# Attention in tiles of 512 tokens, one head pair a step, written out without loops

## The chip, the core and the metric

One core of a Trainium2 chip runs the whole program. The metric is the device time of one execution in microseconds (us), the median of several. A profile of one execution gives, for each engine, the start and length of every instruction. TensorE (PE) multiplies matrices, and its weight loads are listed apart as PEld; VectorE (DVE), ScalarE (ACT) and GpSimd (POOL) work element by element; SyncE (SP) issues most of the transfers.

## What is computed

```
x = x + xattn(layernorm(x), ctx)        # x: 4 x 2048 x 512, ctx: 4 x 128 x 512, 16 heads of 64
    q = x @ Wq + bq;  k = ctx @ Wk + bk;  v = ctx @ Wv + bv
    a = softmax(q k^T / 8, masked keys = -inf);  out = (a v) @ Wo + bo
x = x + ffn(layernorm(x))               # r = sigmoid(xr @ W_r^T), k = relu(xk @ W_k^T)^2
    xr, xk = mixes of x and x one token earlier;  out = r * (k @ W_v^T)
```

All of it is fp32. Each large product is made of three products of a split operand (a high part and the small rest of each factor, `split_passes`: high x high, low x high, high x low), so a "low" part (`x_l`, `q_l`, `e_l`, `o_l`) has to be computed for each operand before its product can end.

## The kernel before

Three parts run one after the other. Part 1 loads and splits weights and makes the keys and values of the four batches. Part 2 is the attention, in 32 tiles of 256 tokens (8 for each batch), and the change is there. Part 3 is the feed-forward layer, in 16 tiles of 512 tokens.

In part 2 a step `step(T, b, ...)` of each engine works on one tile T and goes through its 8 head pairs p. Every engine has its own program in a fixed order, and semaphores tie them together. For one pair TensorE does, in this order: `scores` of (T, p) into `psc` (four terms, two heads of 64 rows each, L580), `query` of (T+1, p) into `pq` (four chunks of three split products, L45 to L47), `output` of the tile before, (T-1, p), into `py` (two blocks of 128 tokens), `guard` of (T+1, p-1) into `pg` (a product whose maxima over the keys keep the exponentials in range, L558) and `values` of (T, p-1) into `px`. All but `output` and the transposes have 256 columns (the tokens); `output` has 512 (the model width).

What a pair passes through: `scores`; two exponentials on ScalarE, one kept whole and one rounded (`exponentials`, L701, L702); their difference on GpSimd (`e_lo`, L774); `values`, which also gives the sums; the inverse of the sums on ScalarE (`sum_inverse_seed`: two Ln, L708 and L709, one Exp, L712); the division on VectorE (`divide`, five operations, L857 to L866); the split of the result (`o_hi` on ScalarE, `o_lo` on GpSimd); `output`, one tile later; a copy (`y_copy`) and the residual sum on GpSimd. Beside this run `q_hi`/`q_lo`, `maxima` on VectorE (L848), the transposed maxima (`max_transpose`, `max_hi`, and a transfer `max_row` within the on-chip memory, which the last term of `scores` reads), and for each tile its normalisation and the transposes and split of x (`transposes` L538, `x_hi`, `x_lo`). The exponentials `e32`, `e_h`, `e_l`, the results `o32`, the sums' inverse `inv0` and the bank `px` are there twice, so that ScalarE and VectorE may be two pairs behind. `pq`, `pg` and `psc` are there once.

The tiles run in hardware loops (`Fori`): two tiles in the body of an inner loop, and around it an outer loop over the batches.

Of the kernel before, what the change touches and what calls it, by code (L numbers as in the profile page):

```python
# [23 lines left out]
P = 128  # L24
# [3 lines left out]
DC = D // P  # L28
PAIRS = HEADS // 2
TOK = 256  # L30
# [5 lines left out]
TPB3 = S // N3  # L36
SCALE = float(DH) ** -0.5
# [12 lines left out]
def norm_stages(nc, t):  # L50

    xa, xn, xa_in, xt_done = t["xa"], t["xn"], t["xa_in"], t["xt_done"]
# [4 lines left out]
    mv = small[:, 6:8, :]  # L57
    ve, y0, ya, rstd, nmr = (small[:, i, :] for i in range(8, 13))

    def statistics(dve, n):  # L60
        dve.wait_ge(xa_in, 16 * n + 16)
        for j in range(TT):
            nc.vector.bn_stats(st[:, j, :], xa[:, j, :]).then_inc(stats, 1)
        dve.drain()
# [11 lines left out]
    def rstd_newton(dve, n):  # L76
        dve.wait_ge(ln_y0, 2 * n + 2)
        dve.wait_ge(xn_ready, TT * n)
# [10 lines left out]
    def normalise(act, n, j):  # L89
        if j == 0:  # L90
            act.wait_ge(rstd_ready, n + 1)
            act.wait_ge(xt_done, 2 * n)
        nc.scalar.activation(xn[:, j, :], xa[:, j, :], ACT.Identity, bias=nmr[:, j:j + 1],
                             scale=rstd[:, j:j + 1]).then_inc(xn_ready, 1)
# [4 lines left out]
def part1(nc, t, d):  # L99

    with ExitStack() as ctx:
# [23 lines left out]
        of_batch = sb("of_batch", [P, 3, B])  # L125
# [28 lines left out]
        with nc.Block() as block:  # L154
            @block.sync
            def _(sp):
# [20 lines left out]
                sp.wait_ge(t["xn_ready"], TT)  # L177
                sp.dma_start(t["xa"], x_t[1]).then_inc(t["xa_in"], 16)
# [64 lines left out]
            def _(dve):  # L243
# [15 lines left out]
                chained(nc.vector.tensor_reduce(mcol[:, :], diag[:, :, :], axis=AX.X, op=ALU.add))  # L259
                chained(nc.vector.tensor_scalar(first[:, :], best[:, :], ramp_col[:, 0:1], None, ALU.is_equal))  # L260
# [18 lines left out]

                chained(nc.vector.tensor_scalar(t["mask_bias"][:, :], mcol[:, :], 1.0, BIG, ALU.subtract, ALU.mult))  # L280
# [65 lines left out]
def part2(nc, t, d):  # L346

    with ExitStack() as ctx:
# [8 lines left out]

        def in_wraw(name, third, shape):
            return nc.alloc_sbuf_tensor_at(name, shape, F32R, offset=t["wraw_at"] + third * 4 * DC * D)
# [3 lines left out]

        kg = in_wraw("kg", 0, [P, PAIRS, 2, KEYS])
        pick = sb("pick", [P, PAIRS // 2, KEYS], F32R)


        v1_h = sb("v1_h", [P, PAIRS, 2, P], F32R)
        vz_l = sb("vz_l", [P, PAIRS, 2, P], F32R)
        ident = t["ident"]  # L370
        xa, xn, xa_in, xn_ready, xt_done = t["xa"], t["xn"], t["xa_in"], t["xn_ready"], t["xt_done"]
# [5 lines left out]
        lnz, inv0, res0, ninv = sb("lnz", [P, TOK]), sb("inv0", [P, 2, TOK]), sb("res0", [P, TOK]), sb("ninv", [P, TOK])  # L377
        o32 = sb("o32", [P, 2, TOK])
        o_h, o_l = sb("o_h", [P, PAIRS, TOK], F32R), sb("o_l", [P, PAIRS, TOK], F32R)
        nmax, nmax_t = sb("nmax", [P, TT, HEADS]), sb("nmax_t", [P, 2, TOK], F32R)  # L380
        xr = sb("xr", [P, TT, D])
        stage = sb("stage", [P, 2, 512])
        mb = t["small"][:, 13, :]
# [7 lines left out]
        mb_in, next_in = [sem("mb_in0"), sem("mb_in1")], sem("next_in")  # L391
        kg_in, k_in, v_in = ([sem(f"{n}{i}") for i in range(2)] for n in ("kg_in", "k_in", "v_in"))
        pick_set, kg_set, v_set = sem("pick_set"), sem("kg_set"), sem("v_set")
        xr_in, m_in, x1_out = sem("xr_in"), sem("m_in"), sem("x1_out")
# [6 lines left out]
        y_mm, y_read, x1_done = sem("y_mm"), sem("y_read"), sem("x1_done")  # L401

        AHEAD = 2
# [4 lines left out]
        def steps(eng, step):  # L408

            step(0, 0, 0, first=True, opens=True)  # L410
            with eng.Fori(0, B - 1) as b:
                with eng.Fori(0, (TPB - 2) // 2) as i:
                    step(b * TPB + i * 2 + 1, b, 1)
                    step(b * TPB + i * 2 + 2, b, 0)
                step(b * TPB + (TPB - 1), b, 1, switch=True)
                step(b * TPB + TPB, b + 1, 0, opens=True)
            with eng.Fori(0, (TPB - 4) // 2) as i:
                step(i * 2 + (B - 1) * TPB + 1, B - 1, 1)
                step(i * 2 + (B - 1) * TPB + 2, B - 1, 0)
            step(TILES - 3, B - 1, 1, third_next=False)  # L420
            step(TILES - 2, B - 1, 0, third_next=False, after_next=False)
            step(TILES - 1, B - 1, 1, third_next=False, after_next=False, next_tile=False)

        def behind(T, p, lag, first):

            if p >= lag:
                return [(T, p - lag)]
            return [] if first else [(T - 1, PAIRS + p - lag)]

        KG, KK, VV = 2, 2, 4  # L430
        HALF = [slice(0, PAIRS // 2), slice(PAIRS // 2, PAIRS)]

        with nc.Block() as block:
            @block.sync
            def _(sp):
# [19 lines left out]
                def load_x(n, to, s):  # L455
                    sp.dma_start(to[:, :, :], x_t[n]).then_inc(s, 16)

                def max_row(n, half):
                    sp.wait_ge(maxt_done, 2 * n + half + 1)
                    sp.dma_start(nmax_t[DH:DH + PAIRS, half, :].bitcast(F32),  # L460
                                 nmax_t[0:PAIRS, half, :].bitcast(F32)).then_inc(m_in, 16)

                sp.dma_start(mb[:, 0:1], t["mask_bias"][:, 0:1]).then_inc(mb_in[0], 16)
                for half in range(2):
                    load_kg(0, half)
                for half in range(2):
                    load_k(0, half)
                for half in range(2):
                    load_v(0, half)
                sp.wait_ge(xn_ready, 2 * TT)  # L470
                load_x(2, xa, xa_in)
                max_row(0, 0)

                def store(R):
                    sp.wait_ge(x1_done, TT * R + TT + ONE)
                    sp.dma_start(x1_t[R], xr[:, :, :]).then_inc(x1_out, 16)

                def step(T, b, odd, switch=False, opens=False, third_next=True, after_next=True, next_tile=True, first=False):
                    if opens:
                        sp.wait_ge(exp_done, PAIRS * T + AHEAD)  # L480
                        sp.dma_start(mb[:, 1:2], t["mask_bias"][:, bass.ts(b, 1)]).then_inc(mb_in[1], 16)
                    if switch:
                        sp.wait_ge(g_mm, PAIRS * T + PAIRS // 2)
                        load_kg(b + 1, 0)
                    if not first:
                        sp.wait_ge(x1_out, T * 16)
                        load_x(T - 1, xr, xr_in)
                    max_row(T, 1)
                    if switch:
                        sp.wait_ge(g_mm, PAIRS * T + PAIRS)  # L490
                        load_kg(b + 1, 1)
                    if third_next:
                        sp.wait_ge(xn_ready, TT * T + 3 * TT)
                        load_x(T + 3, xa, xa_in)
                    if not next_tile:
                        sp.wait_ge(g_mm, PAIRS * TILES)
                        sp.wait_ge(q_mm, PAIRS * TILES)
                        sp.wait_ge(xt_done, 2 * TILES)
# [5 lines left out]
                    if switch:  # L504
                        sp.wait_ge(s_mm, PAIRS * T + PAIRS // 2)
                        load_k(b + 1, 0)
                        sp.dma_start(mb[:, 0:1], t["mask_bias"][:, bass.ts(b + 1, 1)]).then_inc(mb_in[0], 16)
                        sp.wait_ge(pv_mm, PAIRS * T + PAIRS // 2 + AHEAD)
                        load_v(b + 1, 0)
                    if next_tile:  # L510
                        max_row(T + 1, 0)
                    if switch:
                        sp.wait_ge(s_mm, PAIRS * T + PAIRS)
                        load_k(b + 1, 1)
                    if not first:
                        store(T - 1)
                    if switch:
                        sp.wait_ge(pv_mm, PAIRS * T + PAIRS + AHEAD)
                        load_v(b + 1, 1)

                steps(sp, step)
                sp.wait_ge(x1_out, TILES * 16)
                load_x(TILES - 1, xr, xr_in)
                for j in range(TT):
                    sp.wait_ge(x1_done, TT * (TILES - 1) + j + 1 + ONE)
                    sp.dma_start(x1_t[TILES - 1][:, j, :], xr[:, j, :]).then_inc(x1_out, 16)
                sp.wait_ge(x1_out, TILES * 16 + 32)
# [3 lines left out]
            def _(pe):  # L531
                def transposes(n, k, bank=pg):
                    if k == 0:
                        pe.wait_ge(xn_ready, TT * n + TT)
                    for c in (2 * k, 2 * k + 1):
                        for j in range(TT):
                            at = (c % 2) * TOK + j * P
# [754 lines left out]
```

## Time and profile before

| | us |
|---|---|
| median of 3 runs | 1995.92 |
| lowest and highest run | 1991.91, 1996.17 |
| the profiled execution, its own time | 1994.53 |
| its span, first to last instruction | 1992.7 |
| mean granted TensorE clock | 0.985 of 2.4 GHz |
| busy: PE, PEld, DVE, ACT, POOL | 1885.4, 1600.2, 1495.4, 1262.8, 965.7 |

Matmuls are pipelined, and the length of one is modelled and longer than the distance to the next, so "PE busy" doesn't tell how full TensorE is; the distance between the starts of two products does. The profile's time goes by the one execution, 1.4 us under the median.

### The profile page before, as it was taken

To read this page: it belongs to the slowest core of one execution; us is meant where nothing else is said; L and a number is where in the kernel's file an instruction comes from. 1 tells how busy PE (TensorE), PEld (TensorE's weight loads), DVE (VectorE), ACT (ScalarE), POOL (GpSimd) and SP (SyncE) were. 2 spreads that over 40 slices of the span, in tenths; PEclk is the share of its full clock that TensorE was granted. 3 is DMA by queue.
4 is the path that set the end of the run, shared out by engine and by line. 5 is a ranking of instruction groups with operands and counts; after the bars stand their busy time and mean duration, and the time that the engine had idled before them with its cause. 6 is when DMAs were issued, how large, how long until landed. Compare 5 with 4: busy or idle time off the path is not lost. (4 is left out here: it accounts for less than half of the span.)

```text
span 1992.7 us, 36909 instructions
## 1 busy us (share of the span) xinstructions
PE 1885.4 (95%) x11920; PEld 1600.2 (80%) x11920; DVE 1495.4 (75%) x2870; ACT 1262.8 (63%) x2665; POOL 965.7 (48%) x830
## 2 busy tenths in 40 slices
PE   7789999999999999999999999998799999999999
PEld 6678888887888887888888888887688787887877
DVE  5577778876787787777887778767787786877865
ACT  4367777776777776777777777766544454454542
POOL 3245656565656565565656565656233333333322
PEclk9799999999999999999999999999899999999999
DMA  8501001121011022110113111004112112121111
GB/s 281 182 23 44 32 32 53 60 69 35 33 53 42 32 76 66 38 38 32 42 54 86 33 44 43 32 23 143 59 43 85 42 59 68 42 84 42 43 43 43
DMA packets 90001, 118.30 MB, mean 59 GB/s; under 512 B 25248, under 2 KB 38432, under 8 KB 89888
## 3 DMA queue, kind: packets, MB, share of 16 engines
q1 hardware_dynamic: 85280, 108.50, 16.7%
q10 hardware_dynamic: 4608, 8.39, 1.1%
q8 instruction: 60, 0.98, 0.2%
q14 instruction: 53, 0.43, 0.1%
HBM read 74.40 MB, written 41.94 MB: 58 GB/s over the span
## 5 line engine op out<-in xcount | busy, mean ns | idle before, releaser
L774 POOL TENSOR_TENSOR e_l<-e,e_h 128x512 fp32r<-128x512 f32 x256 | 336.1, 1313 | 457.3 <-ACT e_h L702 457.2
L45 PE MATMUL pq<-x_h,wq_h 128*128 128x256 f32 x1024 | 314.6, 307 | 49.6 <-DVE q_l L843 47.8
L46 PE MATMUL pq<-x_l,wq_h 128*128 128x256 f32 x1024 | 292.8, 286 | 0.0
L47 PE MATMUL pq<-x_h,wq_l 128*128 128x256 f32 x1024 | 292.6, 286 | 0.0
L45 PEld LDWEIGHTS pq<-x_h,wq_h 128*128 128x128 f32 x1024 | 197.9, 193 | 79.2 <-DVE q_l L843 54.0
L708 ACT ACTIVATE lnz<-px 64x256 f32<-64x256 f32 x256 | 97.1, 379 | 230.7 <-PE px L47 226.0
L778 POOL TENSOR_TENSOR o_l<-o,o_h 128x256 fp32r<-128x256 f32 x256 | 192.4, 752 | 79.9 <-ACT o_h L716 79.9
L857 DVE TENSOR_TENSOR res<-px,inv 64x256 f32<-64x256 f32 x256 | 109.5, 428 | 161.1 <-ACT inv L712 153.8
L848 DVE TENSOR_REDUCE nmax<-pg 128x4 f32<-128x512 f32 x256 | 175.9, 687 | 68.8 <-PE pg L558 62.7
L45 PE MATMUL py<-wo_h,o_h 128*128 128x512 f32 x512 | 207.4, 405 | 0.0
L46 PE MATMUL py<-wo_l,o_h 128*128 128x512 f32 x512 | 202.7, 396 | 0.0
L47 PE MATMUL py<-wo_h,o_l 128*128 128x512 f32 x512 | 202.6, 396 | 0.0
L46 PEld LDWEIGHTS pq<-x_l,wq_h 128*128 128x128 f32 x1024 | 199.0, 194 | 1.3
L47 PEld LDWEIGHTS pq<-x_h,wq_l 128*128 128x128 f32 x1024 | 198.7, 194 | 0.0
L701 ACT ACTIVATE e<-psc,small 128x512 f32<-128x512 f32 x256 | 172.5, 674 | 30.6 <-PE psc L580 30.6
L861 DVE SCALAR_TENSOR_TENSOR ninv<-res,inv 128x256 f32<-128x256 f32 x256 | 178.1, 696 | 8.7
L702 ACT ACTIVATE e_h<-psc,small 128x512 fp32r<-128x512 f32 x256 | 173.9, 679 | 0.0
L686 ACT ACTIVATE q_h<-pq,bq_col 128x256 fp32r<-128x256 f32 x256 | 121.5, 475 | 82.0 <-PE pq L47 81.7
L843 DVE SCALAR_TENSOR_TENSOR q_l<-pq,bq_col,q_h 128x256 fp32r<-128x256 f32 x256 | 123.9, 484 | 41.2 <-ACT q_h L686 35.2
L45 PE MATMUL px<-e_h,v_h 128*128 128x256 f32 x512 | 145.3, 284 | 2.4 <-DVE o L866 2.1
L47 PE MATMUL px<-e_h,vz_l 128*128 128x256 f32 x512 | 143.8, 281 | 0.0
L46 PE MATMUL px<-e_l,v_h 128*128 128x256 f32 x512 | 143.7, 281 | 0.0
(180 smaller groups left out, 5164.8 us busy)
## 6 DMA issues: line engine op xcount, KB each, us to landing
rows<-in_x_dram SPq DMA_DIRECT2D x32, 512.0 KB, 3.6
xr<-in_x_dram SPq DMA_DIRECT2D x32, 512.0 KB, 3.6
x_scratch<-xr SPq DMA_DIRECT2D x31, 512.0 KB, 2.8
out_dram<-res SPq DMA_DIRECT2D x15, 1024.0 KB, 5.1
x<-x_scratch SPq DMA_DIRECT2D x12, 1024.0 KB, 7.6
rows<-x_scratch SPq DMA_DIRECT2D x4, 1024.0 KB, 7.0
wraw<-in_L_xattn_Wk_dram SPq DMA_DIRECT2D x2, 1024.0 KB, 9.1
wraw<-in_L_xattn_Wv_dram SPq DMA_DIRECT2D x2, 1024.0 KB, 7.4
```

Of the source, the lines that this page charges most:

```text
L45: nc.tensor.matmul(out, w_h, x_h, start=first, stop=False)
L46: nc.tensor.matmul(out, w_h, x_l, start=False, stop=False)
L47: return nc.tensor.matmul(out, w_l, x_h, start=False, stop=last)
L686: nc.scalar.activation(q_h[:, p, :], pq[:, 0:TOK], ACT.Identity, bias=t["bq_col"][:, p:p + 1]).then_inc(qh_done, 1)
L701: nc.scalar.activation(both(e32), psc[:, :, 0:TOK], ACT.Exp, bias=mb[:, col:col + 1], scale=SCALE)
L702: nc.scalar.activation(both(e_h), psc[:, :, 0:TOK], ACT.Exp, bias=mb[:, col:col + 1], scale=SCALE).then_inc(exp_done, 1)
L774: nc.gpsimd.tensor_tensor(e_l[:, p % 2, :], e32[:, p % 2, :], e_h[:, p % 2, :], ALU.subtract).then_inc(el_done, 1)
L778: nc.gpsimd.tensor_tensor(o_l[:, p, :], o32[:, p % 2, :], o_h[:, p, :], ALU.subtract).then_inc(ol_done, 1)
L843: nc.vector.scalar_tensor_tensor(q_l[:, p, :], pq[:, 0:TOK], t["bq_col"][:, p:p + 1], q_h[:, p, :], ALU.add, ALU.subtract).then_inc(ql_don ...
L848: nc.vector.tensor_reduce(nmax[:, :, 2 * p:2 * p + 2], pg[:, :].rearrange("p (j h k) -> p j h k", j=TT, h=2), axis=AX.X, op=ALU.max, negat ...
L857: nc.vector.tensor_tensor(res0[DH:P, :], px[p % 2][DH:P, 0:TOK], inv0[DH:P, p % 2, :], ALU.mult)
L861: nc.vector.scalar_tensor_tensor(ninv[:, :], res0[:, :], 2.0, inv0[:, p % 2, :], ALU.subtract, ALU.mult).then_inc(norm_step, 1)
```

## The change

Part 2 is written anew. A tile has 512 tokens (16 tiles, 4 for each batch), and a step `s` is one head pair of one tile: 128 steps, written out by a Python loop with no hardware loop and with constants in all waits. In step s TensorE does `scores(s)`, `query(s+3)`, every second step a `max_transpose` for two pairs, one `output`, `values(s)` and `guard(s+3)`. Queries are kept in a ring of four. An `output` is now one block of 128 tokens and four of the eight pairs (12 products), so a block's result comes in two halves, each added to the residual row by GpSimd; 8 such units for each tile run 5 steps late. `e32`, `e_h`, `e_l`, `o32`, `inv0`, `x_h`, `x_l` and the pair of banks `px` are there once; a bank `pq` or `py` holds 512 columns. `e_lo` is done a head at a time, and `values` waits for it in the middle. The split of x moves from GpSimd to VectorE (`x_lo`). In one step of each tile, p = 4, named `turn` in the code, the next tile's x is transposed, chunk by chunk, into `pg`, `pg`, `pq` and `py` between the other products, and the first `query` of that tile, in the next step, waits for all four chunks' `x_lo`. Part 1 normalises 512 tokens in place of 256. Part 3's outer loop is written out too; nothing else of it changes.

```diff
-TOK = 256
+TOK = 512
...
+GROUP = 2
+AHEAD = 3
+QRING = 4
+OUT_LAG = 5
...
-        nc.scalar.activation(xn[:, j, :], xa[:, j, :], ACT.Identity, bias=nmr[:, j:j + 1],
+        nc.scalar.activation(xa[:, j, :], xa[:, j, :], ACT.Identity, bias=nmr[:, j:j + 1],
...
-        x_h, x_l = in_wraw("x_h", 1, [P, 2, DC, TOK]), in_wraw("x_l", 2, [P, 2, DC, TOK])
-        q_h = sb("q_h", [P, PAIRS, TOK], F32R)
-        q_l = sb("q_l", [P, PAIRS, TOK], F32R)
-        e32, e_h, e_l = sb("e32", [P, 2, 512]), sb("e_h", [P, 2, 512], F32R), sb("e_l", [P, 2, 512], F32R)
...
+        x_h, x_l = in_wraw("x_h", 1, [P, DC, TOK]), in_wraw("x_l", 2, [P, DC, TOK])
+        q_h, q_l = sb("q_h", [P, QRING, TOK], F32R), sb("q_l", [P, QRING, TOK], F32R)
+        e32, e_h, e_l = sb("e32", [P, 2, TOK]), sb("e_h", [P, 2, TOK], F32R), sb("e_l", [P, 2, TOK], F32R)
...
-        pq, px, py = bank("pq"), [bank("px0"), bank("px1")], [bank("py0"), bank("py1")]
-        psc = ctx.enter_context(nc.psum_tensor("psc", [P, 2, 512], F32))
-        pg = bank("pg")
...
+        pq, py = bank("pq"), bank("py")
+        psc, px, pg = two_banks("psc"), two_banks("px"), two_banks("pg")
...
+        x_banks = [pg[:, 0, :], pg[:, 1, :], pq[:, :], py[:, :]]
...
+        def output_at(s):
+
+            i = s - OUT_LAG
+            return i if 0 <= i < UNITS - TT else None
+
+        def output_of(i):
+
+            return i // PAIRS, i % PAIRS // TT, i % TT
...
+                    for h in range(2):
+                        nc.tensor.matmul(px[:, h, :], v1_h[:, p, h, :], e_h[:, h, :], start=True, stop=False)
+                        nc.tensor.matmul(px[:, h, :], vz_l[:, p, h, :], e_h[:, h, :], start=False, stop=False)
+                        pe.wait_ge(el_done, 2 * s + h + 1)
+                        last = nc.tensor.matmul(px[:, h, :], v1_h[:, p, h, :], e_l[:, h, :], start=False, stop=True)
...
+                for s in range(-AHEAD, UNITS + OUT_LAG - TT):
+                    T, p = place(s)
+                    turn = p == PAIRS - AHEAD - 1 and 0 <= T < TILES - 1
...
+                    if 0 <= s < UNITS:
+                        scores(s)
+                    if s + AHEAD < UNITS:
+                        query(s + AHEAD)
+                    g = maxima_group(s)
+                    if g is not None:
+                        max_transpose(g)
+                    if turn:
+                        pe.wait_ge(max_done, s + AHEAD)
+                        transposes(T + 1, 0)
+                        transposes(T + 1, 1)
+                    i = output_at(s)
+                    if i is not None:
...
+                        output(i, py[:, :])
+                    if turn:
+                        pe.wait_ge(ql_done, s + AHEAD + 1)
+                        transposes(T + 1, 2)
+                    if 0 <= s < UNITS:
+                        values(s)
+                    if turn:
+                        if i is not None:
+                            pe.wait_ge(y_read, i + 1)
+                        transposes(T + 1, 3)
+                    if s + AHEAD < UNITS:
+                        if g is not None:
+                            pe.wait_ge(maxt_done, g + 1)
+                        if turn:
+                            pe.wait_ge(xl_done, DC * (T + 1) + 2)
+                        guard(s + AHEAD)
...
+                def e_lo(s):
+                    pool.wait_ge(exp_done, s + 1)
+                    for h in range(2):
+                        nc.gpsimd.tensor_tensor(e_l[:, h, :], e32[:, h, :], e_h[:, h, :], ALU.subtract).then_inc(el_done, 1)
...
+                    if 0 <= s + AHEAD - 1 < UNITS:
+                        maxima(s + AHEAD - 1)
+                    if 0 <= s - 1 < UNITS:
+                        divide(s - 1)
+                    if s + AHEAD < UNITS:
+                        q_lo(s + AHEAD)
+                    if turn:
+                        for c in range(3):
+                            x_lo(T + 1, c)
+                    if p == PAIRS - 1 and T + 2 < TILES:
+                        statistics(dve, T + 2)
+                    if p == 0 and 0 <= T < TILES - 1:
+                        rstd_newton(dve, T + 1)
+                    if turn:
+                        x_lo(T + 1, 3)
...
-            with eng.Fori(0, B - 1) as b:
+            for b in range(B - 1):
```

TensorE from one pair's guard to the next pair's scores, before (`pg` guard, `px` values, `psc` scores):

```order
L558 MATMUL pg<-kg,q_h 128x256 x2
L45 MATMUL px<-e_h,v_h 128x256
L46 MATMUL px<-e_l,v_h 128x256
L47 MATMUL px<-e_h,vz_l 128x256
L45 MATMUL px<-e_h,v_h 128x256
L46 MATMUL px<-e_l,v_h 128x256
L47 MATMUL px<-e_h,vz_l 128x256
L580 MATMUL psc<-q_h,k_h 128x256 x2
L580 MATMUL psc<-q_h,k_l 128x256 x2
L580 MATMUL psc<-q_l,k_h 128x256 x2
L580 MATMUL psc<-nmax_t,pick 128x256 x2
```

The same stretch now, from the values on:

```order
L602 MATMUL px<-e_h,v_h 128x512
L603 MATMUL px<-e_h,vz_l 128x512
L605 MATMUL px<-e_l,v_h 128x512
L602 MATMUL px<-e_h,v_h 128x512
L603 MATMUL px<-e_h,vz_l 128x512
L605 MATMUL px<-e_l,v_h 128x512
L567 MATMUL pg<-kg,q_h 128x256 x4
L591 MATMUL psc<-q_h,k_h 128x512 x2
L591 MATMUL psc<-q_h,k_l 128x512 x2
L591 MATMUL psc<-q_l,k_h 128x512 x2
```

The products have 512 columns in place of 256. The values wait for the exponentials and for the division of the step before at their start, and for each head's low part in the middle, and guard has moved behind them.

ScalarE before, a pair in which x is split too (`lnz` and `inv` sums' inverse, `e`, `e_h` exponentials, `x_h` and `stage` copies of x; REGISTER_ALU and ISA rows work out waits):

```order
L708 ACTIVATE lnz<-px 64x256
L709 ACTIVATE lnz<-px 64x256
L712 ACTIVATE inv<-lnz 128x256
L701 ACTIVATE e<-psc,small 128x512
L702 ACTIVATE e_h<-psc,small 128x512
L677 ISA
L679 REGISTER_ALU
L680 REGISTER_ALU
L681 ACTIVATE x_h<-pg 128x512
L682 ACTIVATE stage<-pg 128x512
L685 REGISTER_ALU
L686 ACTIVATE q_h<-pq,bq_col 128x256
```

ScalarE now, the step `turn`, from its exponentials to those of the next step:

```order
L695 ACTIVATE e_h<-psc,mask_bias 128x1024
L680 ACTIVATE q_h<-pq,bq_col 128x512
L675 ACTIVATE x_h<-pg 128x512 x2
L711 ACTIVATE o_h<-o 128x512
L717 ACTIVATE stage<-py 128x512
L675 ACTIVATE x_h<-pq 128x512
L702 ACTIVATE inv<-px 64x512
L703 ACTIVATE inv<-px 64x512
L705 ACTIVATE inv<-inv 128x512
L675 ACTIVATE x_h<-py 128x512
L695 ACTIVATE e<-psc,mask_bias 128x1024
L695 ACTIVATE e_h<-psc,mask_bias 128x1024
```

The inverse of the sums of a pair stands right ahead of the exponentials of the next pair; `o_h` waits for the division of the step before; the last chunk of x has moved behind the inverse of the sums.

## Rows read from the trace of the kernel before

**Rows 1.** Busy time by stage: start:end, length, then each engine's busy us (x instructions), clock, DMA.
```profile
...
64.60:105.30 40.70, 24.27 (x130) 21.70 (x128) 19.26 (x40) 12.39 (x24) 6.93 (x8) 0.71 0.46 129
105.30:1391.10 1285.80, 1227.31 (x8960) 1066.93 (x8960) 990.11 (x2077) 938.74 (x2150) 748.16 (x666) 0.99 0.15 49
1391.10:1992.70 601.60, 582.98 (x2608) 469.07 (x2608) 445.50 (x701) 282.95 (x460) 188.10 (x144) 0.99 0.16 54
...
```

**Rows 2.** TensorE in time, pair 2 of a tile (start us, duration us, engine, line, ...).
```profile
...
885.41 0.38 PE L580 MATMUL psc<-q_h,k_h 64*128 64x256 f32 x2
...
886.08 0.39 PE L45 MATMUL pq<-x_h,wq_h 128*128 128x256 f32 x1
...
887.61 0.40 PE L45 MATMUL py<-wo_h,o_h 128*128 128x512 f32 x1
...
889.02 0.39 PE L558 MATMUL pg<-kg,q_h 128*128 128x256 f32 x2
889.25 0.28 PE L45 MATMUL px<-e_h,v_h 128*128 128x256 f32 x1
...
889.84 0.28 PE L47 MATMUL px<-e_h,vz_l 128*128 128x256 f32 x1
890.05 0.39 PE L580 MATMUL psc<-q_h,k_h 64*128 64x256 f32 x2
...
```

**Rows 3.** The same view one tile earlier: pair 2, then the transposes of pair 3.
```profile
...
845.35 0.39 PE L580 MATMUL psc<-q_h,k_h 64*128 64x256 f32 x2
...
850.67 0.66 PE L538 MATMUL pg<-ident,rows 128*128 128x128 f32 x4
851.08 0.37 PE L45 MATMUL pq<-x_h,wq_h 128*128 128x256 f32 x1
...
```

**Rows 4.** Weight loads of the query product, grouped by line (busy us, mean ns).
```profile
...
L46 PEld LDWEIGHTS pq<-x_l,wq_h 128*128 128x128 f32 x1024 | 199.0, 194 | 1.3
...
```

**Rows 5.** ScalarE, GpSimd and VectorE operations of the pair chain, grouped by line.
```profile
...
L774 POOL TENSOR_TENSOR e_l<-e,e_h 128x512 fp32r<-128x512 f32 x256 | 336.1, 1313 | 457.3 <-ACT e_h L702 457.2
...
L861 DVE SCALAR_TENSOR_TENSOR ninv<-res,inv 128x256 f32<-128x256 f32 x256 | 178.1, 696 | 8.7
L848 DVE TENSOR_REDUCE nmax<-pg 128x4 f32<-128x512 f32 x256 | 175.9, 687 | 68.8 <-PE pg L558 62.7
...
L701 ACT ACTIVATE e<-psc,small 128x512 f32<-128x512 f32 x256 | 172.5, 674 | 30.6 <-PE psc L580 30.6
...
L857 DVE TENSOR_TENSOR res<-px,inv 64x256 f32<-64x256 f32 x256 | 109.5, 428 | 161.1 <-ACT inv L712 153.8 <-POOL o_l L778 3.2
...
L716 ACT ACTIVATE o_h<-o 128x256 fp32r<-128x256 f32 x256 | 106.6, 417 | 3.1 <-DVE o L866 3.1
...
L93 ACT ACTIVATE rows<-rows,small 128x512 f32<-128x512 f32 x64 | 51.4, 806 | 0.0
...
L1069 ACT ACTIVATE mk_h<-mix 128x512 fp32r<-128x512 f32 x64 | 40.5, 633 | 65.3 <-DVE mix L1199 65.3
...
```

**Rows 6.** ScalarE in time after the values product that ends group 2.
```profile
...
890.15 0.38 ACT L708 ACTIVATE lnz<-px 64x256 f32<-64x256 f32 x1 [1.56 <-PE px L47]
...
```

**Rows 7.** The first score product and what releases it, in time.
```profile
...
102.87 0.37 ACT L693 ACTIVATE nmax_t<-psc 8x256 fp32r<-8x256 f32 x1
...
105.36 0.38 PE L580 MATMUL psc<-q_h,k_h 64*128 64x256 f32 x2 [2.53 <-issue]
...
```

**Rows 8.** TensorE in time where the outer loop turns back.
```profile
...
460.95 0.39 PE L580 MATMUL psc<-q_h,k_h 64*128 64x256 f32 x2 [1.96 <-issue]
...
463.72 0.38 PE L580 MATMUL psc<-q_l,k_h 64*128 64x256 f32 x1 [2.15 <-issue]
...
```

**Rows 9.** TensorE in time in the first steps: a wait.
```profile
...
137.29 0.28 PE L580 MATMUL psc<-nmax_t,pick 64*128 64x256 f32 x2
139.31 0.38 PE L45 MATMUL pq<-x_h,wq_h 128*128 128x256 f32 x1 [1.74 <-DVE q_l L843]
...
```

**Rows 10.** Busy time and clock, as in group 1, in the stretch that follows.
```profile
...
139.80:143.20 3.40, 3.40 (x19) 3.40 (x18) 0.87 (x2) 0.78 (x2) 1.54 (x2) 0.50 0.00 0
...
```

More of the change, by code:

```diff
@@ L467, in _ @@
                     load_k(0, half)
+                load_x(1)
                 for half in range(2):
                     load_v(0, half)
[L470 to L482, printed above, removed]
+                for j in range(TT):
+                    load_xr(0, j)
@@ L663, in _, with output @@
-                steps(pe, step)
-                values(TILES - 1, PAIRS - 1, None)
-                for c in range(PAIRS):
-                    output(TILES - 1, c)
+                def output(i, to):
+                    T, half, j = output_of(i)
+                    if j == 0:
+                        pe.wait_ge(ol_done, PAIRS * T + half * TT + TT)
+                    w = slice(j * P, (j + 1) * P)
+                    for c in range(TT):
+                        c8 = half * TT + c
+                        last = split_passes(nc, to, o_h[:, c8, w], o_l[:, c8, w],
+                                            t["wo_h"][:, c8, :], t["wo_l"][:, c8, :], c == 0, c == TT - 1)
+                    last.then_inc(y_mm, 1)
@@ L668, in _ @@
+                pe.wait_ge(y_read, UNITS - TT)
+                pe.wait_ge(ql_done, UNITS)
+                pe.wait_ge(exp_done, UNITS)
+                for j in range(TT):
+                    output(UNITS - TT + j, y_banks_last[j])
             @block.scalar
@@ new lines, in _ @@
+                for c in range(DC):
+                    x_hi(0, c)
+                for s in range(-AHEAD, UNITS + OUT_LAG - TT):
+                    T, p = place(s)
+                    turn = p == PAIRS - AHEAD - 1 and 0 <= T < TILES - 1
+                    if 0 <= s < UNITS:
+                        exponentials(s)
+                    if s + AHEAD < UNITS:
+                        q_hi(s + AHEAD)
+                    g = maxima_group(s)
+                    if g is not None:
+                        max_hi(g)
+                    if turn:
+                        x_hi(T + 1, 0)
+                        x_hi(T + 1, 1)
+                    if 0 <= s - 1 < UNITS:
+                        o_hi(s - 1)
+                    if 0 <= T < TILES - 1:
+                        if p == 0:
+                            rsqrt_seed(act, T + 1)
+                        if p == 1:
+                            normalise(act, T + 1, 0)
+                        if p == 2:
+                            normalise(act, T + 1, 1)
+                            normalise(act, T + 1, 2)
+                        if p == 3:
+                            normalise(act, T + 1, 3)
+                    i = output_at(s)
+                    if i is not None:
+                        y_copy(i)
+                    if turn:
+                        x_hi(T + 1, 2)
+                    if 0 <= s < UNITS:
+                        sum_inverse_seed(s)
+                    if turn:
+                        x_hi(T + 1, 3)
@@ L832, in _ @@
[L832 to L843 removed]
+                    ones_at = ident[r, h * (DH + 1):h * (DH + 1) + 2 * GROUP:2]
```

601 lines of the change are left out of this document (240 added, 361 removed).

## The prediction, made before the changed kernel ran

> **What bounds the kernel now.** I read the stages first, then TensorE in time inside one tile, then the operations of the other engines, then the waits. The attention takes 1285.8 of the 1992.7 us, and in it the other engines have room: TensorE is listed as busy for 1227 us, VectorE for 990, ScalarE for 939, GpSimd for 748 [rows 1]. That listing overstates TensorE, so the reader should look at starts. In one plain pair the groups start at 885.41 (scores), 886.08 (query), 887.61 (output), 889.02 (guard), 889.25 (values) and 890.05 (next scores): 0.67 + 1.53 + 1.41 + 0.23 + 0.80 = 4.64 us, with no gap between products [rows 2]. TensorE is the bound there. But a tile of 8 pairs takes 885.41 - 845.35 = 40.06 us [rows 2, 3], not 37.1, so 2.9 us a tile go to transposes and waits. Two places outside the tiles cost too: where the outer loop turns back, TensorE idles 1.96 and then 2.15 us [rows 8] (two such turns), and before the first scores there are 40.7 us, with TensorE listed busy for 24.3 [rows 1].
>
> **The products.** Twelve query products of 256 columns take 1.53 us, 0.128 each; six output products of 512 columns take 1.41, 0.235 each [rows 2]. So a product of double width costs about 0.115 more than one of 256, and two of 256 cost only 0.02 more than one of 512. What is saved besides is the break at each change of kind of product, once for 512 tokens in place of twice. A step of the changed kernel: scores 0.67 + 4 x 0.115 = 1.13 (the two heads of a term start together), query 1.53 + 12 x 0.115 = 2.91, output 12 x 0.235 = 2.82, values 0.80 + 6 x 0.115 = 1.49, guard 2 x 0.23 = 0.46: 8.81 us, against 2 x 4.64 = 9.28. That is 0.47 x 128 = 60 us if nothing waits.
>
> The weight loads, halved in number, could be worth more. A load is listed at 194 ns [rows 4], longer than the 128 ns between two query products [rows 2], so loads run beside products, and at most some 0.01 us of each is exposed, which the 0.115 already holds. The Trainium skill, TensorE: Matmul & The Clock Gate, section "The mechanism", says that a weight load overlaps products in flight only where the row groups differ, and puts a load at 107 ns; by it the 26 loads that a step drops (8 scores, 12 query, 6 values) would give an estimated 26 x 0.107 x 128 = 356 us. The rows speak against it, since the query's loads and products use the same 128 rows.
>
> **What has to hide behind 8.81 us.** Durations at double width: ScalarE takes 417 ns for 256 columns and 633 for 512, so 0.216 more for 256 [rows 5]; VectorE's 428 ns for 256 and 687 for 512 give 0.26 to 0.27 [rows 5]; GpSimd does 512 columns in 1.313 [rows 5]. Let T0 be the end of a step's values. An Ln starts 890.15 - 889.84 = 0.31 after the last product's start at 256 columns [rows 2, 6], so at T0 + 0.2. Two Ln of 0.38 + 0.22 [rows 6] and an Exp of 0.63 end at T0 + 2.1. The exponentials, 0.674 + 2 x 0.216 = 1.11 each [rows 5], end at 4.33, and GpSimd's two low parts at 5.7 and 7.0. TensorE meanwhile has guard, scores, query and output, 0.46 + 1.13 + 2.91 + 2.82 = 7.32; it needs the low parts at 7.8 and 8.5. Slack: 2.1 and 1.5 us. The division (five operations of 0.428 + 0.27, with gaps 3.6) ends at 5.8, needed at 7.32: slack 1.5. The row of maxima leaves ScalarE at about T0 + 6.0; from the end of that copy, 102.87 + 0.37, to scores takes 2.12 us by the first one [rows 7], so it is there at 8.1, needed at 9.7. The tightest is ScalarE's own queue at p = 2: `o_h` waits for the division, 5.8 to 6.5, two normalisations of 0.806 [rows 5] stand behind it, then `y_copy` (0.63) until 8.75, and only then the next Ln, due at 9.0. So the single buffers hold by 0.25 us in one step of eight and by over 1 us in the others. On VectorE the statistics at p = 7 (four operations of about 0.69 and small ones, 3.5) and the Newton steps at p = 0 end just when maxima are due; they push the division by about 1 us, inside its slack. I cost all of this at nothing.
>
> **What does not hide.** In each turn, 16 transposes: four take 851.08 - 850.67 = 0.41 [rows 3], so 1.65, as before. The last chunk of x is copied by ScalarE only after the inverse of the sums, T0 + 2.1 to 2.73, and split by VectorE until 3.5; the next query could start at 0.41 + 0.46 + 1.13 = 2.0. TensorE waits 1.5 us. The maxima's transposes, four every second step, 0.4. The rest of the sum: 120 full steps x 8.81 = 1057; 60 x 0.4 = 24; 14 turns x (1.65 + 1.5) = 44. The first five steps have no output and go at the chain of 7.3 (the low parts' end, 7.0, and a last product), 36.5, with the first turn 39; the last three, without query, 22. After the last values: inverse 2.1, division to 5.8, `o_h` 6.5, `o_l` 7.9, then four outputs of 2.82: 19. The way into part 3 is unchanged, 3.4. Together 1057 + 24 + 44 + 39 + 22 + 19 + 3 = 1208, against 1285.8 [rows 1]: -77, in which the two loop turns (about 5 us each with the slow clock behind them) are gone. The opening holds three chains of query, `q_hi`, `q_lo` in place of eight (4.6 to 7.5 us each, by the clock, against 2.8 to 4.3): -12 to 0, I take -7. Part 1 normalises two more blocks, 2 x 0.81 + 2 x 0.69: 0 to +3, I take +2. Part 3 and its written-out loop: its products are as dense as before, 0. Transfers: twice the issues of x1 and residual rows at half or quarter size; they stay a step or more ahead. Sum -82: 1994.5 - 82 = 1912.
>
> **The rivals.**
> *Slow clock after each turn's wait.* A wait of 1.74 us at 139.31 [rows 9] was followed by a stretch of 3.4 us at a granted clock of 0.50, 1.2 GHz [rows 10]; a wait of 1.5 is near it. Against it: that first wait came after a sparse stretch. Price: at most half of 3.4, 1.7 x 15 = 25: 1937. The same page of the Trainium skill, section "A second HAM failure mode: psum-queue depth-cycling", says that small waits between groups of products, from going round the banks, keep the clock swinging; the trace before agrees only for such longer waits.
> *The queues of ScalarE and VectorE eat part of it.* `ninv`, an operation on memory alone, has a mean of 696 ns where its neighbours of that width take 428 [rows 5]: it is held up now and then. If each division is late by some 1.1 us, ScalarE's `o_h`, `y_copy` and next Ln are late in three steps of eight and more; 0.3 to 0.6 us a step, 1948 to 1985.
> *Slower.* The same ring, from Ln through division, `o_h`, `y_copy` to the next Ln, becomes the period. It decides from 82 / 120 = 0.7 us a step on, a ring of 9.5 us where I count 7.2 on a plain step (6.5 and the copy), so it must be 2.3 longer: one held-up division and one more operation of GpSimd ahead of the low parts (1.3). Then about 2020. For it: two of everything became one. Against: each duration above is from rows.
> *No change.* The same at 9.3 to 9.5: 1988 to 2000.
> *Weight loads* in the way of products after all: a larger gain than forecast, for which the rows leave no room, since a load of 194 ns [rows 4] can't fit between starts 128 ns apart. By the page's figure the time would be an estimated 1912 - 356 = 1556.
>
> **How the numbers follow.** Forecast 0.53 (its own range 1890 to 1935), slow clock 0.11, partly eaten 0.14, no change 0.04, slower 0.16, weight loads 0.02. Faster by over 0.2% (4 us, about what a measurement of this kernel tells from no change): 0.53 + 0.11 + 0.14 + 0.02 = 0.80; same 0.04; slower 0.16. The profiled time is 1.4 us under the median of the runs; I predict 1912. The range, 1885 to 1990, leaves out the slower case and the weight loads, 0.18, and little at its ends.
>
> **What would show it.** Right: the distance between scores of plain steps is 8.7 to 9.3, query products stand 0.23 apart, the query behind a turn waits 1 to 2 us on `x_l`, and TensorE has no other wait over 0.3 in a tile. Wrong: values waiting on `e_l` or on `o` in plain steps (the ring), Ln starting well after the values because `y_copy` is late, scores waiting on the row of maxima, or a clock of 0.5 in each tile. The sum fails most easily by a queue that I take as ordered in time, above all ScalarE's.

## The result, and the profile after

The changed kernel takes 1908.9 us, median of four runs (1906.17 to 1909.24); the kernel before, on the same chip, 1993.91 (1989.18 to 1996.17). The ratio is 0.9574, 95% interval 0.9552 to 0.9595: 85 us less. The profiled execution took 1906.17 us, the shortest of the four, its span 1904.4. Line numbers below are those of each kernel's own text. Where an experiment is set against the changed kernel, the difference is that of the medians; by the ratios to the kernel before, which was timed beside each, some come out 1 to 2 us otherwise.

The stages of the changed kernel, in the columns of [rows 1]: part 1, the opening, the attention, part 3.

```profile
0.00:67.80 67.80, 51.33 (x224) 42.77 (x224) 39.07 (x58) 30.25 (x33) 23.47 (x12) 0.95 0.77 263
67.80:101.20 33.40, 18.02 (x70) 13.35 (x68) 16.57 (x24) 7.46 (x11) 1.92 (x4) 0.80 0.67 204
101.20:1303.40 1202.20, 1167.59 (x5820) 908.13 (x5821) 825.94 (x1162) 830.66 (x1231) 740.93 (x573) 1.00 0.16 51
1303.40:1904.40 601.00, 581.69 (x2608) 468.48 (x2608) 445.23 (x701) 283.06 (x460) 187.96 (x144) 0.99 0.16 55
```

Against [rows 1] the attention went from 1285.8 to 1202.2 (-83.6), the opening from 40.7 to 33.4 (-7.3), part 3 from 601.6 to 601.0 (-0.6), and part 1, which began the opening at 64.6 and now does at 67.8, grew by 3.2. Together -88.3 in the span, 3 more than the medians give, since the profiled execution lies 2.7 under the median of its four.

TensorE in time, one plain step of the changed kernel, the first product of each group (start us, duration us, engine, line, operation, operands):

```profile
597.83 0.50 PE L591 MATMUL psc<-q_h,k_h 64*128 64x512 f32 x2
...
598.96 0.50 PE L49 MATMUL pq<-x_h,wq_h 128*128 128x512 f32 x1
...
601.86 0.40 PE L49 MATMUL py<-wo_h,o_h 128*128 128x512 f32 x1
...
604.65 0.39 PE L602 MATMUL px<-e_h,v_h 128*128 128x512 f32 x1
...
606.04 0.63 PE L567 MATMUL pg<-kg,q_h 128*128 128x256 f32 x4
606.60 0.50 PE L591 MATMUL psc<-q_h,k_h 64*128 64x512 f32 x2
...
```

The distances are 1.13 (scores), 2.90 (query), 2.79 (output), 1.39 (values) and 0.56 (guard): 8.77 us, with no gap. Plain steps of the steady attention (without the first and last steps of all and the two steps of each tile in which x is turned) stand 8.73 to 8.77 apart, those with the maxima's transposes 9.18 or 9.19. Two plain pairs of the kernel before took 9.28 [rows 2].

The operations beside TensorE in the same step (an idle time before the instruction, and what ended it, stand in brackets):

```profile
597.53 0.59 ACT L702 ACTIVATE inv<-px 64x512 f32<-64x512 f32 x1 [0.78 <-PE px L605]
...
598.75 0.63 ACT L705 ACTIVATE inv<-inv 128x512 f32<-128x512 f32 x1
599.29 1.10 ACT L695 ACTIVATE e<-psc,mask_bias 128x1024 f32<-128x1024 f32 x1
600.29 1.11 ACT L695 ACTIVATE e_h<-psc,mask_bias 128x1024 fp32r<-128x1024 f32 x1
...
601.47 2.55 POOL L762 TENSOR_TENSOR e_l<-e,e_h 128x512 fp32r<-128x512 f32 x2 [2.57 <-ACT e_h L695]
...
602.26 0.69 DVE L837 SCALAR_TENSOR_TENSOR o<-px,res 64x512 f32<-64x512 f32 x1
...
605.80 0.39 PE L605 MATMUL px<-e_l,v_h 128*128 128x512 f32 x1
...
```

ScalarE had been idle for 0.78 when the first Ln began. The second low part ends at 601.47 + 2.55 = 604.02 and is needed at 605.80; the division ends at 602.95, and the values that overwrite its input start at 604.65. So all of it hides here, with 1.8 and 1.7 us to spare. Over all steps of the steady attention the division's room is 1.3 us at its least.

What doesn't hide is the turn from one tile to the next. The same view there:

```profile
661.37 0.59 ACT L702 ACTIVATE inv<-px 64x512 f32<-64x512 f32 x1 [0.73 <-PE px L605]
...
662.59 0.63 ACT L705 ACTIVATE inv<-inv 128x512 f32<-128x512 f32 x1
...
662.91 0.40 PE L591 MATMUL psc<-nmax_t,pick 64*128 64x512 f32 x2
663.13 0.58 ACT L675 ACTIVATE x_h<-py 128x512 fp32r<-128x512 f32 x1
...
663.74 0.69 DVE L813 TENSOR_TENSOR x_l<-py,x_h 128x512 fp32r<-128x512 f32 x1 [2.38 <-ACT x_h L675]
...
664.58 0.47 PE L49 MATMUL pq<-x_h,wq_h 128*128 128x512 f32 x1 [1.27 <-DVE x_l L813]
...
```

From the last scores product to the first query product there are 1.67 us, where a plain step has 0.33 (607.40 to 607.73 in the step that follows the one above): a wait of 1.34. The bracket's 1.27 counts from the last product's modelled end. The last chunk of x is rounded only after the three operations of the inverse, split on VectorE after that, and the query waits. TensorE's waits in sum (time in us, times, longest us):

```profile
...
PE pq L49 <- DVE x_l L813: 23.4, 16, 4.3
...
```

Fifteen turns of 1.27 and one longer wait make up the 23.4.

### The profile page after: what moved, and what is told of

Its sections match the earlier page's. It is cut to its first block and busy times, and to the rows that moved or that the text cites. A ratio compares the mean times of both kernels' runs of the same rounds, so it can differ in the third digit from the quotient of the medians.

```text
span 1904.4 us, 23852 instructions
## 1 busy us (share of the span) xinstructions
PE 1818.6 (95%) x8720; PEld 1432.7 (75%) x8720; DVE 1326.8 (70%) x1944; ACT 1151.4 (60%) x1735; POOL 954.3 (50%) x732
## 5 line engine op out<-in xcount | busy, mean ns | idle before, releaser
L824 DVE TENSOR_REDUCE nmax<-pg 128x8 f32<-128x1024 f32 x128 | 156.3, 1221 | 238.4 <-PE pg L567 238.2
L49 PE MATMUL pq<-x_h,wq_h 128*128 128x512 f32 x512 | 215.2, 420 | 23.4 <-DVE x_l L813 23.4
L51 PE MATMUL pq<-x_h,wq_l 128*128 128x512 f32 x512 | 201.7, 394 | 0.0
L50 PE MATMUL pq<-x_l,wq_h 128*128 128x512 f32 x512 | 201.4, 393 | 0.0
L766 POOL TENSOR_TENSOR o_l<-o,o_h 128x512 fp32r<-128x512 f32 x128 | 165.6, 1294 | 22.6 <-ACT o_h L711 22.6
L779 POOL TENSOR_TENSOR xr<-stage,xr 128x512 f32<-128x512 f32 x124 | 159.7, 1288 | 22.4 <-ACT stage L717 22.3
L49 PEld LDWEIGHTS pq<-x_h,wq_h 128*128 128x128 f32 x512 | 96.4, 188 | 87.0 <-issue 65.6
L695 ACT ACTIVATE e<-psc,mask_bias 128x1024 f32<-128x1024 f32 x128 | 140.9, 1101 | 3.5 <-PE psc L591 3.5
L695 ACT ACTIVATE e_h<-psc,mask_bias 128x1024 fp32r<-128x1024 f32 x128 | 141.8, 1108 | 0.0
L51 PEld LDWEIGHTS pq<-x_h,wq_l 128*128 128x128 f32 x512 | 96.7, 189 | 22.3
```

What stands on the lines that cost most here:

```text
L49: nc.tensor.matmul(out, w_h, x_h, start=first, stop=False)
L50: nc.tensor.matmul(out, w_h, x_l, start=False, stop=False)
L51: return nc.tensor.matmul(out, w_l, x_h, start=False, stop=last)
L695: last = nc.scalar.activation(e[:, :, :], psc[:, :, :], ACT.Exp, bias=t["mask_bias"][:, b:b + 1], scale=SCALE)
L766: nc.gpsimd.tensor_tensor(o_l[:, s % PAIRS, :], o32[:, :], o_h[:, s % PAIRS, :], ALU.subtract).then_inc(ol_done, 1)
L779: nc.gpsimd.tensor_tensor(xr[:, j, :], stage[:, i % 2, :], xr[:, j, :], ALU.add).then_inc(x1_done, 1)
```

## The experiments

The theory: the gain is TensorE's own. A step is a row of products without a gap, and fewer changes between kinds of products (64-row ones, the scores, and 128-row ones, all others), slightly cheaper wide products and no loop turns make it shorter, while the other engines stay hidden. The rivals: weight loads saved; a chain over ScalarE, GpSimd and VectorE that is about to bound the step; a clock lowered by the turns' waits.

**The loop turns: loops_out.** The kernel before, with its outer loop written out:

```diff
-            with eng.Fori(0, B - 1) as b:
+            for b in range(B - 1):
```

> The kernel before with only the outer loop of the attention written out; the inner loop over pairs of tiles stays. If the two turns of the outer loop cost what their waits show (1.96 + 2.15 us and the slow clock behind them), 9 to 12 us are gone: a ratio of 0.994 to 0.9955 to before. Rival, that much of the gain comes from having no loops: 0.98 or less. Rival, that longer code costs what the turns gave: 0.999 to 1.001.

1981.59 us against 1991.34, ratio 0.9946 (0.9931 to 0.9962): -9.8 us. The waits of [rows 8] are gone. So about 10 of the 85 us come from dropping the outer loop alone. The inner loop, still there, shows no price: its tiles take 40.05 to 40.09 us, whether it turns in them or not.

**Weight loads: query_256.** The changed kernel, each query made in two halves of 256 columns: 24 products and 24 loads in place of 12, nothing else.

```diff
-                    for k in range(DC):
-                        last = split_passes(nc, pq[:, :], ..., x_h[:, k, :], x_l[:, k, :], ...)
+                    for half in range(2):
+                        m = slice(half * 256, half * 256 + 256)
+                        for k in range(DC):
+                            last = split_passes(nc, pq[:, m], ..., x_h[:, k, m], x_l[:, k, m], ...)
```

> The changed kernel, but each query product of 512 columns done as two of 256, so 24 products and 24 weight loads a step in place of 12. By the distances between starts (0.12 for 256 columns, 0.235 for 512) it loses 0.05 to 0.2 us a step, 6 to 26 us: 1915 to 1935. If weight loads stand in the way of products by an estimated 107 ns each (the page's rule), it loses 12 x 0.107 x 128 = 164 us: about 2073.

1921.56 us, ratio 0.9644 (0.9629 to 0.9658): 12.7 more than the changed kernel. TensorE in time, two of the query products:

```profile
...
606.37 0.28 PE L50 MATMUL pq<-x_l,wq_h 128*128 128x256 f32 x1
606.48 0.28 PE L51 MATMUL pq<-x_h,wq_l 128*128 128x256 f32 x1
...
```

And the loads of one of the three products, grouped (busy us, mean ns):

```profile
...
L51 PEld LDWEIGHTS pq<-x_h,wq_l 128*128 128x128 f32 x1024 | 197.4, 193 | 0.0
...
```

Products stand 0.12 us apart while each load is listed at 0.193, so the loads run under the products. Plain steps are 8.85 in place of 8.75: 0.10 us for twelve more products and loads, 8 ns each. The Trainium skill, TensorE: Matmul & The Clock Gate, section "The mechanism", says that a load overlaps products in flight only where the row groups differ, or from a background weight buffer; had only the row groups counted, the same page's section "LDWEIGHTS (loading the stationary operand)" would give, as an estimate, 107 ns x 12 x 128 = 164 us. The loads here use the same 128 rows as the products, and 12.7 us were lost, not 164; that agrees with the second way, though no run here shows the buffer itself.

**Changes of kind: scores_apart.** The first query chunk is moved between the second and third score terms in 110 steps. No product is added; the array changes between 64-row and 128-row products twice more in a step.

```diff
                     for i, ... in enumerate(...):
+                        if i == 2 and split:
+                            query(s + AHEAD, range(1))
...
-                        query(s + AHEAD)
+                        query(s + AHEAD, range(1 if apart(s) else 0, DC))
```

> The changed kernel, but the first of the four chunks of each step's query (three products) stands between the second and the third term of the scores, so that TensorE goes from 128-row products to 64-row ones and back twice a step in place of once; the work is the same, and the 16 queries that open a tile stay whole. If each such change costs what the starts show (0.09 into the scores, 0.19 within them, 0.06 behind), it loses 0.25 to 0.35 us in each of 112 steps: +28 to +40, 1937 to 1949. If the changes cost nothing and the gain came from the width of the products alone: within 5 of 1909. The later exponentials (0.7 us) lie inside the slack of 1.5.

1955.86 us against 1992.65, ratio 0.9815 (0.9802 to 0.9828). That is 47 us over the changed kernel, more than expected. TensorE in time:

```profile
620.68 0.40 PE L598 MATMUL psc<-q_h,k_l 64*128 64x512 f32 x2
621.00 0.50 PE L49 MATMUL pq<-x_h,wq_h 128*128 128x512 f32 x1
621.34 0.40 PE L50 MATMUL pq<-x_l,wq_h 128*128 128x512 f32 x1
621.58 0.40 PE L51 MATMUL pq<-x_h,wq_l 128*128 128x512 f32 x1
621.90 0.52 PE L598 MATMUL psc<-q_l,k_h 64*128 64x512 f32 x2
622.25 0.41 PE L598 MATMUL psc<-nmax_t,pick 64*128 64x512 f32 x2
622.58 0.50 PE L49 MATMUL pq<-x_h,wq_h 128*128 128x512 f32 x1
622.92 0.39 PE L50 MATMUL pq<-x_l,wq_h 128*128 128x512 f32 x1
...
```

Within a kind products stand 0.23 apart; at each change the next starts 0.32 to 0.33 later, and the one behind that again 0.34 or 0.35. One way into 128-row products and out again costs about 4 x 0.10 us. The steps agree: 9.16 and 9.56 in place of 8.75 and 9.19, 0.40 on the mean, and 110 x 0.40 = 44; the other 3 us fall mostly on the first five steps, which go at the chain's pace. A change of bank alone shows no such break: from query to output to values to guard, all of 128 rows, the starts of the step above stay 0.23 or 0.24 apart. The kernel before, in the pair of [rows 2], shows the same breaks with products of 256 columns:

```profile
...
885.20 0.28 PE L47 MATMUL px<-e_h,vz_l 128*128 128x256 f32 x1
885.41 0.38 PE L580 MATMUL psc<-q_h,k_h 64*128 64x256 f32 x2
885.63 0.28 PE L580 MATMUL psc<-q_h,k_l 64*128 64x256 f32 x2
...
885.87 0.28 PE L580 MATMUL psc<-nmax_t,pick 64*128 64x256 f32 x2
886.08 0.39 PE L45 MATMUL pq<-x_h,wq_h 128*128 128x256 f32 x1
886.30 0.28 PE L46 MATMUL pq<-x_l,wq_h 128*128 128x256 f32 x1
...
```

The four distances are 0.21, 0.22, 0.21 and 0.22, where products within a kind stand 0.12 apart: 0.38 for the round trip. The kernel before made it twice for 512 tokens, the changed kernel makes it once, at 0.40. That saves 0.36 us a step, some 46 us in 128 steps, the largest part of the gain.

**The turn: x_first.** ScalarE rounds the last chunk of x before the inverse, not behind it.

```diff
                     if turn:
+                        x_hi(T + 1, 3)
                     sum_inverse_seed(s)
-                    if turn:
-                        x_hi(T + 1, 3)
```

> The changed kernel, but in the turn ScalarE copies the last chunk of x ahead of the inverse of the sums in place of behind it. If the wait of 1.46 us at the query behind each of 15 turns is only that order, it falls to 0 to 0.3 us and the time by 17 to 22 us, to 1887 to 1892. Rival: the inverse, 0.6 us later, holds up the low parts and the division, and the wait turns up at the values: 1905 to 1910.

1887.61 us (1886.89 to 1889.93), ratio 0.9477 (0.9462 to 0.9491): 21.3 less than the changed kernel, and the fastest version of this study. The same turn in time:

```profile
653.26 0.60 ACT L675 ACTIVATE x_h<-py 128x512 fp32r<-128x512 f32 x1 [1.10 <-PE py L542]
653.88 0.59 ACT L702 ACTIVATE inv<-px 64x512 f32<-64x512 f32 x1
...
653.89 0.69 DVE L812 TENSOR_TENSOR x_l<-py,x_h 128x512 fp32r<-128x512 f32 x1 [1.01 <-ACT x_h L675]
...
654.42 0.40 PE L591 MATMUL psc<-nmax_t,pick 64*128 64x512 f32 x2
...
654.75 0.50 PE L49 MATMUL pq<-x_h,wq_h 128*128 128x512 f32 x1
...
```

The query follows the scores by 0.33, as in any step. The step behind the transposes falls from 10.46 to 9.16, 1.30 x 15 = 20. The inverse is 1.0 later than in the changed kernel, and no other step of the steady attention grows.

**The chain's room: scalar_plus_1, scalar_plus_10, scalar_plus_5.** ScalarE gets idle copies ahead of the inverse in each step, where they delay everything in the chain: one of 512 columns, ten of 50, or five of 512 that wait for each other.

```diff
+                    for k in range(5):                       # 1, and 10 of 50 columns, in the others
+                        if s or k:
+                            act.wait_ge(idle_done, 5 * s + k)   # in scalar_plus_5 alone
+                        nc.scalar.activation(idle[:, :], px[:, 0, :], ACT.Identity).then_inc(idle_done, 1)
```

> The changed kernel with one more ScalarE copy (512 columns, 0.6 us) in each step, ahead of the inverse of the sums; its result is not used. If a plain step has a slack of 1.5 us or more behind TensorE, only the 15 turns wait longer, 0.6 us each: +5 to +15, 1914 to 1924. If ScalarE's ring is the period already, +0.6 x 128 = 77: about 1986.

1928.36 us, ratio 0.9678 (0.9662 to 0.9695): 19.5 more, where 5 to 15 were expected; a chain without room would have cost 77. Plain steps are unchanged at 8.73 to 8.77 and 9.19. The step behind each turn is 0.62 longer (9.3 us in 15), and the first five and last two steps, which go at the chain's pace, are 6.7 longer together. Behind two of the 15 turns another 1.6 us each is lost; the query's wait, 1.88 in every turn, at one of these two, and the stretch after it (columns as in [rows 1]):

```profile
372.86 0.47 PE L49 MATMUL pq<-x_h,wq_h 128*128 128x512 f32 x1 [1.88 <-DVE x_l L816]
```

```profile
374.40:377.80 3.40, 3.40 (x12) 2.39 (x11) 2.92 (x6) 0.69 (x1) 2.73 (x2) 0.50 0.86 236
```

> The changed kernel with ten more ScalarE copies of 50 columns in each step ahead of the inverse of the sums, 2.6 to 3.1 us together, results not used. The chain of a plain step is 7.0 us by the slacks after the change (8.97 less 1.9), so it becomes 9.6 to 10.1, the bound: 0.6 to 1.1 us in 7 steps of 8, 2.6 to 3.1 in each turn, and the first and last steps in full: +125 to +190, 2034 to 2099, slower than the kernel before. If the single buffers leave more room than that, less than +60.

1949.21 us against 1992.65, ratio 0.9783 (0.9768 to 0.9798): some 40 more, where 125 to 190 were expected. The copies were the fault. Grouped by line:

```profile
...
L704 ACT ACTIVATE idle<-px 128x50 f32<-128x50 f32 x1280 | 147.4, 254 | 69.7 <-PE px L606 69.6
...
```

Each is listed at 254 ns, but 1280 of them have ScalarE busy for only 147.4 us, 115 ns each: they overlap, and ten add about 1.1 us, not 2.5. Plain steps are 8.73 to 8.77 and 9.16 to 9.19 even so. The turns wait longer, 2.44 us in the trace's brackets (once 2.64), and behind seven of the 15 a stretch has a granted clock of 0.50.

So the third kernel chains five copies of 512 columns, 3.12 us in all.

> The changed kernel with five more ScalarE copies of 512 columns in each step ahead of the inverse of the sums, one behind the other by a semaphore, about 0.66 us each and 3.3 together, results not used. If the chain from values through inverse, exponentials and low parts to the next values is 7.0 us in a plain step, it becomes 10.3 and the period of every step (8.97 before): a plain step of 10.2 to 10.5, and with 3.3 more in the turns, the first and the last steps 2080 to 2120 in all, slower than the kernel before. If the chain is shorter or the engines slip past one another, a plain step stays under 9.8 and the time under 2030.

2175.1 us (two runs) against 1990.61, ratio 1.0922 (1.0888 to 1.0956). Now the chain is the bound. In time, from the end of one division to that of the next:

```profile
1005.41 0.69 DVE L843 SCALAR_TENSOR_TENSOR o<-px,res 64x512 f32<-64x512 f32 x1
...
1006.16 0.50 PE L604 MATMUL px<-e_h,v_h 128*128 128x512 f32 x1 [0.93 <-DVE o L843]
...
1007.92 3.12 ACT L707 ACTIVATE idle<-px 128x512 f32<-128x512 f32 x5 [0.66 <-issue]
...
1011.06 0.59 ACT L708 ACTIVATE inv<-px 64x512 f32<-64x512 f32 x1
...
1015.80 0.69 DVE L843 SCALAR_TENSOR_TENSOR o<-px,res 64x512 f32<-64x512 f32 x1
...
```

Plain steps are 10.34 to 10.40, inside the expected 10.2 to 10.5: 10.37 - 3.12 = 7.25 us is the chain of the changed kernel itself: values, inverse, division, and back to the next values. That leaves 8.75 - 7.25 = 1.5 us in a plain step. The values wait for the division, not, as the expectation had the chain, for the low parts. And ScalarE had been idle for 0.66 when the copies began, so its own queue, `o_h` and `y_copy`, is not what holds a plain step.

The total is above what was expected. The step from p = 3 to p = 4 takes 11.0: at p = 2, with two normalisations in ScalarE's queue, the copies begin 0.75 behind the end of the values, right behind `y_copy`, where in most steps it is 0.09, so that the division for which the values of p = 3 wait is late. The turn itself takes 12.0 with its transposes, and the step behind it 15.0 to 16.2: its query waits 4.40 for `x_l`, and at each of the 15 turns a stretch has a granted clock of 0.50.

**The end: x_first_end.** On x_first, the last four outputs use their first three pairs before they wait for the eighth.

```diff
-                for j in range(TT):
-                    output(UNITS - TT + j, y_banks_last[j])
+                for part in range(2):
+                    pe.wait_ge(ol_done, UNITS - 1 + part)
+                    for j in range(TT):
+                        for c in (range(TT - 1) if part == 0 else [TT - 1]):
...
```

> The kernel with the last chunk of x copied ahead of the inverse (1887.6 us), and the last four outputs done with their first three pairs before the wait for the eighth pair's low part. The wait of 5.3 us there is then filled with 36 products (8.4 us): 4 to 5.5 us less, 1882 to 1884. If the wait moves to the part behind: within 1 of 1887.6.

1889.91 us against 1992.65, ratio 0.9484 (0.947 to 0.9497): the same as x_first. In time, at the end:

```profile
1262.66 0.40 PE L51 MATMUL py<-wo_h,o_l 128*128 128x512 f32 x1
...
1265.82 0.63 ACT L718 ACTIVATE o_h<-o 128x512 fp32r<-128x512 f32 x1 [3.61 <-DVE o L843]
...
1266.36 0.58 ACT L724 ACTIVATE stage<-py 128x512 f32<-128x512 f32 x1
...
1266.99 0.79 PE L49 MATMUL py<-wo_h,o_h 128*128 128x512 f32 x1 [3.93 <-ACT stage L724]
...
```

From the last product before to the first of these outputs there are still 4.33 us (5.28 in the changed kernel). The first of them needs the bank that the copy on L724 empties, and that copy stands on ScalarE behind `o_h`, which waits for the last division. The expectation had overlooked the copy's place in the queue. Moving it was not tried.

## Why the prediction came out

1912 was predicted and 1908.9 measured, -82 against -85 in the medians and -88.3 in the span. By the steps of the sum:

- **The products.** 8.81 was predicted for a plain step, 8.73 to 8.77 measured, and 0.42 to 0.46 more with the maxima's transposes against 0.4. Inside, guard took 0.56 and values 1.39, where 0.46 and 1.49 were put down; the change of kind falls at another place. One term was mis-sized: "two of 256 cost only 0.02 more than one of 512" came from dividing the whole 1.53 us of [rows 2] by twelve, the change of kind included. query_256 shows 0.008. The break, which the prediction names but prices only inside its groups, is the larger part: about 0.36 of the 0.53 us saved in a plain step. The group sums held all the same, since each group's break was kept whole in its base. Part of that is luck: the 0.115 for a doubled width does not follow from the two figures beside it, 0.235 - 0.128 = 0.107, by which a step would have come to 8.63 and the sum to some 20 us less; the runs bear out 0.115 (0.235 - 0.120).
- **The weight loads** as a way to a larger gain: out, by query_256. The 356 us put beside this rival counted the row groups alone.
- **What has to hide.** Inverse, exponentials, low parts and division end 2.1, 4.1, 6.75 and 5.7 us after T0, here 597.27, the guard's start 0.56 before the scores (predicted 2.1, 4.33, 7.0, 5.8). The slacks of 1.5 are 1.8 and 1.7. The 0.25 us at p = 2 was too tight a count: ScalarE is idle before the Ln of that step for 0.74 or 0.75 in most tiles (0.02 in the first, 0.47 once).
- **What does not hide.** The wait on the last chunk of x was put at 1.5 and is 1.34 in each of 15 turns; x_first, which takes its cause away, gives back 21.3 us. A full tile was 74.74 us (8 x 8.81 + 1.6 + 3.15 = 75.2 predicted); over 15 tiles that is 7 us, about the difference between the 1208 counted for the attention and the 1202.2 measured. First steps took 6.9 to 7.5 (7.3 predicted), and what follows the last values 20.6 (19).
- **The opening and part 1**: -7.3 and +3.2, predicted -7 and +2. Why the opening's -7.3 is what it is was not tested; the range there was -12 to 0.

The rivals. *Slow clock after each turn's wait* did not come: no stretch of steady attention has a clock of 0.50. It was not far off. [rows 9, 10] had it behind a bracket of 1.74 us after a sparse stretch; behind the turns' 1.27 it never came, behind 1.88 in two of 15, behind 2.44 in seven, and with 4.40 it came in all. The Trainium skill, TensorE: Matmul & The Clock Gate, section "A second HAM failure mode: psum-queue depth-cycling", puts such swings down to short idle times between groups of products; here they show at the longer waits alone.
*The queues eat part of it* did not come either. The operation on memory alone, which was held up before at 696 ns for 256 columns [rows 5], now has 692 for 512 (busy us, mean ns), like its neighbours. Small operations of the Newton steps take longer in its place, a mean of 1114 ns below against 151 for the like operation of two columns before, and TensorE waits for none of them:

```profile
...
L832 DVE SCALAR_TENSOR_TENSOR res<-res,inv 128x512 f32<-128x512 f32 x128 | 88.6, 692 | 4.4
...
L84 DVE TENSOR_TENSOR small<-small 128x4 f32<-128x4 f32 x16 | 17.8, 1114 | 3.5 <-ACT small L78 3.5
...
```

*Slower, by the ring* named a real danger, but for a plain step the wrong path. The prediction's ring went from Ln through division, `o_h` and `y_copy` to the next Ln, 7.2 us; what scalar_plus_5 makes the bound goes from the division back through the values, 7.25 + 3.12. That 7.2 and 7.25 lie so near is chance. The prediction's own path, over ScalarE's queue, shows only around p = 2, the place that it called the tightest.

Of the 85 us, some 46 are the changes of kind, 12.7 the query's width and 9.8 the outer loop's turns. About 4 more are the opening less part 1. Width of scores and values (the rest of the 0.53, some 0.07 us a step, 9 us), fewer waits and transposes in a tile, and the ends were not measured alone. By place, the two traces give for the attention's 83.6: 75 in the 14 steady tiles (80.1 against 74.74 us for 512 tokens), 10 in the outer loop's turns and 7 in the first tile, while the last 512 tokens cost 9 more than before. The terms were measured in different kernels, so that they need not add up exactly.

## What to carry to other kernels

Price TensorE by the distance between starts and price a change between kinds of products by itself: here 0.40 us for a round trip counted more than the 0.10 that twelve wider products saved. Before a step is doubled, follow the longest chain over the other engines once round against TensorE's step, to a tenth of a microsecond; 7.25 against 8.75 was enough. Follow every way round: the one that binds need not be the one that was feared. Then look at the one place in a tile where another order on a queue costs TensorE a wait: moving one copy ahead of three operations gave 21 us more.

## What the runs showed of the hardware

- A change between 64-row and 128-row products costs about 0.10 us ahead of the first product and 0.10 behind it, in each direction: starts 0.32 to 0.35 apart in place of 0.23 (scores_apart), 0.21 or 0.22 in place of 0.12 (the kernel before).
- Weight loads of 193 ns disappear under products that start 120 ns apart (query_256).
- Ten independent ScalarE copies of 50 columns, listed at 254 ns, kept the engine busy 115 ns each; 512-column copies chained by a semaphore took 3.12 us for five (scalar_plus_10, scalar_plus_5).
- The granted clock fell to 0.50, 1.2 GHz, behind idle times of TensorE of 1.88 us in two of 15 turns (scalar_plus_1), of 2.44 in seven (scalar_plus_10), at idle times of 4.40 in all (scalar_plus_5), never behind 1.27 (the changed kernel).
